# Graph attention on one core: x is loaded with two neighbouring rows to a partition, and a row tile is every second row of 256

### Which function is being tuned?

```python
def _L0_gnn_ref(hidden, adj, W, b):
    hw = hidden[None, :, :] * W[:, None, :]
    e = jnp.einsum('knd,md->knm', hw, hidden) + b[:, None, None]
    e = jax.nn.leaky_relu(e, negative_slope=LEAKY_SLOPE)
    neg = jnp.asarray(NEG_INF, dtype=e.dtype)
    alpha = jnp.where(adj == 1, e[0], neg)
...
    alpha = jax.nn.softmax(alpha, axis=-1)
    return alpha @ hidden
x = _layernorm(x + _L0_gnn_ref(x, adj, L0_gnn_W, L0_gnn_b), axis=-1)
```

### Which lines change?

Partition p of x's pair a now holds rows 256a + 2p and 256a + 2p + 1, next to each other, so that each partition reads 1 KB of neighbouring bytes at a time in place of 512 bytes. Tile 2a + b is then rows 256a + b, 256a + b + 2, and so on. The rows of adj and of the output follow: each load of adj and each store takes every second row of 256. The columns stay in their natural order: the transposes of x write PSUM with a step of two elements, so that the transposed x (f16) lies in natural order; the scores read 128 columns of it with a step of two as weights; the transposes of the probabilities read 128 of their f32 columns with a step of two as weights and write as before. The first piece of the scaled, transposed x is 256 columns in place of 128. The general path behind the loop is changed in the same way (for adj above 1; it isn't taken with these inputs).

```diff
-    x_rows = x_d.rearrange("(t p) d -> p t d", p=P)
-    adj_tiles = adj_d.rearrange("(t p) m -> p t m", p=P)
-    out_tiles = out_d.rearrange("(t p) d -> p t d", p=P)
+    x_rows = x_d.rearrange("(a p b) d -> p a b d", p=P, b=2)
+    adj_rows = adj_d.rearrange("(a p b) m -> b p a m", p=P, b=2)
+    out_rows = out_d.rearrange("(a p b) d -> b p a d", p=P, b=2)
...
+        def block_of(ap, t):
+
+            a, b = t // 2, t % 2
+            return ap[:, 2 * P * a:2 * P * a + 2 * P].rearrange("q (p b) -> q b p", b=2)[:, b, :]
+
+        def rows_of(ap, a, b):
+
+            return ap[:, bass.ds(2 * P * a, 2 * P)].rearrange("q (p b) -> q b p", b=2)[:, b, :]
...
-                sp.dma_start(x[:, n * c:n * c + n, :], x_rows[:, n * c:n * c + n, :]).then_inc(x_loaded[c], 16)
+                sp.dma_start(x[:, n * c:n * c + n, :], x_rows[:, n // 2 * c:n // 2 * c + n // 2, :, :]).then_inc(x_loaded[c], 16)
                 if c == 1:
-                    sp.dma_start(adj[:, 0, 0:N // 2], adj_tiles[:, 0, 0:N // 2]).then_inc(adj_begun[0], 16)
...
+                    sp.dma_start(adj[:, 0, 0:N // 2], adj_rows[0, :, 0, 0:N // 2]).then_inc(adj_begun[0], 16)
...
-                        sp.dma_start(adj[:, s, :], adj_tiles[:, bass.ds(i, 1), :]).then_inc(adj_loaded[s], 16)
+                        sp.dma_start(adj[:, s, :], adj_rows[s, :, bass.ds(j, 1), :]).then_inc(adj_loaded[s], 16)
...
-                sp.dma_start(out_tiles[:, bass.ds(k, 1), :], normed[:, s, :]).then_inc(stored[s], 16)
+                sp.dma_start(out_rows[s, :, bass.ds(a, 1), :], normed[:, s, :]).then_inc(stored[s], 16)
...
-                    last = nc.tensor.transpose(set_up_ps(c)[:, P * k:P * k + P], x[:, HALF // P * c + k, :],
-                                               ident[:, :])
+                    last = nc.tensor.transpose(block_of(set_up_ps(c), k), x[:, HALF // P * c + k, :], ident[:, :])
...
-                rows = bass.ds(P * i, P)
-                nc.tensor.matmul(out, xwT_hi[:, rows], xT_hi[:, cols], start=True, stop=False)
-                nc.tensor.matmul(out, xwT_hi[:, rows], xT_lo[:, cols], start=False, stop=False)
+                hi, lo = (rows_of(part, j + off // 2, off % 2) for part in (xwT_hi, xwT_lo))
+                nc.tensor.matmul(out, hi, xT_hi[:, cols], start=True, stop=False)
+                nc.tensor.matmul(out, hi, xT_lo[:, cols], start=False, stop=False)
...
-                    m = g * BANK + k * P
-                    last = nc.tensor.transpose(trans_ps[:, g % 3, P * k:P * k + P], probs[:, off % 2, m:m + P],
-                                               ident[:, :])
+                    last = nc.tensor.transpose(trans_ps[:, g % 3, P * k:P * k + P],
+                                               block_of(probs[:, off % 2, :], g * BLOCKS + k), ident[:, :])
...
-            nc.scalar.activation(xwT_hi[:, 0:P], set_up_ps(0)[:, 0:P], ACT.Copy, scale=w_scaled[:, :])\
+            nc.scalar.activation(xwT_hi[:, 0:2 * P], set_up_ps(0)[:, 0:2 * P], ACT.Copy, scale=w_scaled[:, :])\
```

More of the change, by code:

```diff
@@ L270, in _ @@
             for c in range(QUARTERS):
-                sp.dma_start(x[:, n * c:n * c + n, :], x_rows[:, n * c:n * c + n, :]).then_inc(x_loaded[c], 16)
+                sp.dma_start(x[:, n * c:n * c + n, :], x_rows[:, n // 2 * c:n // 2 * c + n // 2, :, :]).then_inc(x_loaded[c], 16)
                 if c == 1:
-                    sp.dma_start(adj[:, 0, 0:N // 2], adj_tiles[:, 0, 0:N // 2]).then_inc(adj_begun[0], 16)
-            sp.dma_start(adj[:, 0, N // 2:N], adj_tiles[:, 0, N // 2:N]).then_inc(adj_loaded[0], 16)
-            sp.dma_start(adj[:, 1, 0:N // 2], adj_tiles[:, 1, 0:N // 2]).then_inc(adj_begun[1], 16)
-            sp.dma_start(adj[:, 1, N // 2:N], adj_tiles[:, 1, N // 2:N]).then_inc(adj_loaded[1], 16)
+                    sp.dma_start(adj[:, 0, 0:N // 2], adj_rows[0, :, 0, 0:N // 2]).then_inc(adj_begun[0], 16)
+            sp.dma_start(adj[:, 0, N // 2:N], adj_rows[0, :, 0, N // 2:N]).then_inc(adj_loaded[0], 16)
+            sp.dma_start(adj[:, 1, 0:N // 2], adj_rows[1, :, 0, 0:N // 2]).then_inc(adj_begun[1], 16)
+            sp.dma_start(adj[:, 1, N // 2:N], adj_rows[1, :, 0, N // 2:N]).then_inc(adj_loaded[1], 16)
             STORE_LAG = 5
@@ L284, in pair, with store @@
                         sp.wait_ge(mask_ready, QUARTERS * i - QUARTERS)
-                        sp.dma_start(adj[:, s, :], adj_tiles[:, bass.ds(i, 1), :]).then_inc(adj_loaded[s], 16)
+                        sp.dma_start(adj[:, s, :], adj_rows[s, :, bass.ds(j, 1), :]).then_inc(adj_loaded[s], 16)
                     k = i - STORE_LAG
                     if exists(k):
-                        store(k, 1 - s)
-            def store(k, s):
+                        store(k, j - 3 + s, 1 - s)
+            def store(k, a, s):
                 sp.wait_ge(norm_ready, k + 1)
-                sp.dma_start(out_tiles[:, bass.ds(k, 1), :], normed[:, s, :]).then_inc(stored[s], 16)
+                sp.dma_start(out_rows[s, :, bass.ds(a, 1), :], normed[:, s, :]).then_inc(stored[s], 16)
             over_pairs(sp, pair, peeled=3, drained=3)
@@ L300, in _ @@
             with sp.If(general > 0):
[L301 to L304, removed]
+                with sp.Fori(0, PAIRS) as a:
+                    for s in range(2):
+                        sp.dma_start(adj[:, 0, :], adj_rows[s, :, bass.ds(a, 1), :]).then_inc(g_adj, 16)
+                        sp.wait_ge(g_norm, 2 * a + s + 1)
+                        sp.dma_start(out_rows[s, :, bass.ds(a, 1), :], normed[:, 0, :]).then_inc(g_stored, 16)
                 sp.wait_ge(g_stored, 16 * TILES)
@@ L436, in scores @@
                 cols = slice(u * BANK, u * BANK + BANK)
-                rows = bass.ds(P * i, P)
-                nc.tensor.matmul(out, xwT_hi[:, rows], xT_hi[:, cols], start=True, stop=False)
-                nc.tensor.matmul(out, xwT_hi[:, rows], xT_lo[:, cols], start=False, stop=False)
+                hi, lo = (rows_of(part, j + off // 2, off % 2) for part in (xwT_hi, xwT_lo))
+                nc.tensor.matmul(out, hi, xT_hi[:, cols], start=True, stop=False)
+                nc.tensor.matmul(out, hi, xT_lo[:, cols], start=False, stop=False)
                 if first(i, HEAD):
-                    nc.tensor.matmul(out, xwT_lo[:, rows], xT_hi[:, cols], start=False, stop=False)
+                    nc.tensor.matmul(out, lo, xT_hi[:, cols], start=False, stop=False)
                     if h == 0:
@@ L446, in scores @@
                 else:
-                    nc.tensor.matmul(out, xwT_lo[:, rows], xT_hi[:, cols], start=False, stop=True)\
+                    nc.tensor.matmul(out, lo, xT_hi[:, cols], start=False, stop=True)\
                         .then_inc(scores_ready, 1)
@@ L459, in first_scores @@
                 for out, cols in halves:
-                    nc.tensor.matmul(out, xwT_hi[:, 0:P], xT_hi[:, cols], start=True, stop=False)
+                    nc.tensor.matmul(out, block_of(xwT_hi, 0), xT_hi[:, cols], start=True, stop=False)
                 if c == 0:
@@ L463, in first_scores @@
                 for out, cols in halves:
-                    nc.tensor.matmul(out, xwT_lo[:, 0:P], xT_hi[:, cols], start=False, stop=False)
+                    nc.tensor.matmul(out, block_of(xwT_lo, 0), xT_hi[:, cols], start=False, stop=False)
                 pe.wait_ge(xT_split, c + 1)
                 for out, cols in halves:
-                    nc.tensor.matmul(out, xwT_hi[:, 0:P], xT_lo[:, cols], start=False, stop=False)
+                    nc.tensor.matmul(out, block_of(xwT_hi, 0), xT_lo[:, cols], start=False, stop=False)
                 if c == 0:
@@ L544, in _ @@
                     for k in range(HALF // P):
-                        last = nc.tensor.transpose(score_ps[:, c % 2, P * k:P * k + P],
-                                                   x[:, HALF // P * c + k, :], ident[:, :])
+                        last = nc.tensor.transpose(block_of(score_ps[:, c % 2, :], k), x[:, HALF // P * c + k, :],
+                                                   ident[:, :])
                     last.then_inc(g_transposed, 1)
@@ L560, in _ @@
                         for k in range(BLOCKS):
-                            m = g * BANK + k * P
-                            last = nc.tensor.transpose(trans_ps[:, 0, P * k:P * k + P], probs[:, 0, m:m + P],
-                                                       ident[:, :])
+                            last = nc.tensor.transpose(trans_ps[:, 0, P * k:P * k + P],
+                                                       block_of(probs[:, 0, :], g * BLOCKS + k), ident[:, :])
                         last.then_inc(g_probT, 1)
@@ L588, in xwT_high @@
             def xwT_high(c):
-                first_col = P if c == 0 else 0
+                first_col = 2 * P if c == 0 else 0
                 if c == 0:
@@ L765, in _ @@
             split_xT(0)
-            nc.vector.scalar_tensor_tensor(out=xwT_lo[:, 0:P], in0=set_up_ps(0)[:, 0:P], scalar=w_scaled[:, :],
```

(59 more changed lines are left out.)

### What does the profiler show before the change?

One profiled execution on the slowest core, in us unless ns is written; L12 is line 12 of the kernel. 1 busy time (PEld: TensorE's weight loads), 2 busy tenths in 40 slices (PEclk: granted clock), 3 DMA queues, 4 the chain that ended last, 5 costly groups with the idle time before them and its releaser, 6 DMA issues.

```text
span 497.7 us, 12917 instructions
## 1 busy us (share of the span) xinstructions
PE 467.0 (94%) x3891; PEld 358.0 (72%) x3891; DVE 419.0 (84%) x859; ACT 440.9 (89%) x559; POOL 382.6 (77%) x327
## 2 busy tenths in 40 slices
PE   5968899999999999999999999999999999999973
PEld 4435667777777777777777777777777777777763
DVE  3988878898888889989888898888888988888883
ACT  4777889999999999999999999999999999999982
POOL 1656878888789888888888888879888888898710
PEclk9999999999999999999999999999999999999998
DMA  7962334443334444433344444333444433330000
GB/s 229 365 250 63 127 157 171 175 173 107 117 134 170 174 169 174 157 121 101 147 174 174 169 174 154 103 124 146 174 174 169 174 134 120 120 153 5 6 7 16
DMA packets 14353, 71.52 MB, mean 144 GB/s; under 512 B 1792, under 2 KB 9984, under 8 KB 9984
## 3 DMA queue, kind: packets, MB, share of 16 engines
q1 hardware_dynamic: 13664, 71.31, 39.5%
q10 hardware_dynamic: 672, 0.00, 0.1%
HBM read 69.21 MB, written 2.10 MB: 143 GB/s over the span
## 4 chain that ended last, share of the span: by engine, by line
issue 47%; POOL 33%; PE 9%; DVE 3%; ACT 3%; POOLq 2%; DMA 2%; DVEq 0%; SPq 0%; ACTq 0%
POOL mask L330 18%; POOL probs L336 12%; PE work_ps L516 2%; PE work_ps L489 2%; DMA x<-in_x 2%; POOL var_eps L341 1%; PE work_ps L518 1%; DVE probs L835 1%; PE work_ps L411 1%; POOL row_max L353 1%; ACT probT_hi L675 1%; ACT probs L664 1%; ACT relu L646 1%; POOL rstd L344 1%; DVE probT_lo L788 1%
## 5 line engine op out<-in xcount | busy, mean ns | idle before, releaser
L336 POOL TENSOR_TENSOR probs<-probs,relu 128x1024 f32<-128x1024 f32 x93 | 220.3, 2369 | 68.2 <-ACT relu L646 66.2
L516 PE MATMUL work_ps<-xparts,probT_hi 128*128 128x257 f16 x1024 | 196.0, 274 | 5.8 <-DVE probT_lo L788 3.1
L788 DVE SCALAR_TENSOR_TENSOR probT_lo<-work_ps,probT_hi 128x512 f16<-128x512 f32 x256 | 175.1, 684 | 24.9 <-ACT probT_hi L675 19.5
L518 PE MATMUL work_ps<-xparts,probT_lo 128*128 128x129 f16 x1024 | 184.0, 218 | 0.0
L675 ACT ACTIVATE probT_hi<-work_ps 128x512 f16<-128x512 f32 x256 | 151.9, 593 | 27.1 <-PE work_ps L489 15.7
L489 PEld LDWEIGHTS work_ps<-ident,probs 128*128 128x128 f32 x1024 | 126.5, 140 | 54.1 <-issue 4.4
L489 PE MATMUL work_ps<-ident,probs 128*128 128x128 f32 x1024 | 153.6, 273 | 5.5 <-ACT probs L664 5.0
L330 POOL TENSOR_SCALAR mask<-adj 128x1024 bf16<-128x1024 int32 x128 | 135.9, 1063 | 17.7 <-DMA adj<-in_adj 15.3
L664 ACT ACTIVATE probs<-probs,shift 128x1024 f32<-128x1024 f32 x128 | 146.2, 1142 | 1.9 <-DVE shift L816 1.7
L646 ACT ACTIVATE relu<-probs,relu_bias 128x1024 f32<-128x1024 f32 x124 | 141.7, 1143 | 2.2 <-DVE chunk_max L835 1.5
L835 DVE CUSTOM_DVE_ANT_0 probs<-score_ps,mask,chunk_max 128x1024 f32<-128x1024 f32 x93 | 118.4, 1273 | 0.0
(11 more groups left out here) (66 smaller groups left out, 205.8 us busy)
## 6 DMA issues: line engine op xcount, KB each, us to landing
adj<-in_adj SPq DMA_DIRECT2D x30, 2048.0 KB, 7.7
adj<-in_adj SPq DMA_DIRECT2D x4, 1024.0 KB, 10.5
x<-in_x SPq DMA_DIRECT2D x4, 512.0 KB, 10.5
out<-normed SPq DMA_DIRECT2D x32, 64.0 KB, 1.5
w_col<-in_L_gnn_W ACTq DMA_DIRECT2D x1, 2.0 KB, 4.7
b_all<-in_L_gnn_b ACTq DMA_DIRECT2D x1, 2.0 KB, 7.2
```

What stands on the lines that cost most here:

```text
L336: nc.gpsimd.tensor_tensor(part, part, relu[:, c % 2, :], ALU.add).then_inc(leaky_ready, 1)
L516: nc.tensor.matmul(mixed_ps[:, 0:2 * D + 1], hi, xparts[:, m, 0:2 * D + 1], start=(m == 0), stop=False, skip_group_check=True)
L518: last = nc.tensor.matmul(mixed_ps[:, D:2 * D + 1], lo, xparts[:, m, D:2 * D + 1], start=False, stop=(m == TILES - 1), skip_group_check=True)
L788: nc.vector.scalar_tensor_tensor(out=probT_lo[:, g % 4, :], in0=trans_ps[:, g % 3, :], scalar=PROB_SCALE, in1=probT_hi[:, g % 4, :], op0=A ...
```

### How fast was the old version?

| | |
|---|---|
| time, median of 3 runs | 500.05 us (500.04 to 501.59) |
| the profiled execution's own time | 499.57 us |
| its span | 497.7 us |
| TensorE matmul busy | 467.0 us (94%) |
| TensorE weight load busy (overlaps the matmuls) | 358.0 us (72%) |
| VectorE busy | 419.0 us (84%) |
| ScalarE busy | 440.9 us (89%) |
| GpSimd busy | 382.6 us (77%) |
| DMA | 14353 packets, 71.52 MB |
| DMA packets under 512 B, under 2 KB | 1792, 9984 |

### What did the forecast say?

Transfers were taken to pace the opening and TensorE the steady part (busy 376.5 of 380 us). With 1.5 us gained in the opening and the strided loads free, 500.05 less 1.5 gave 498.5 us, range 496.5 to 502.

### Faster or slower?

Slower: a run takes 0.82% more time than it did.

The changed kernel takes 504.38 us (503.98 to 505.48) against 500.11 us (the median of four runs, one more than in the table ahead): 4.3 us longer, a ratio of 1.0082 with a 95% interval of 1.0057 to 1.0106. The profiled execution took 505.48 us; the other three took 503.98 to 504.50 us.

A forecast was written before the change was run, and what follows sets the result against it.

The forecast's parts named there:

- a step of two elements in the weights of the 1024 transposes of the probabilities: Steady part, TensorE: f32 weight loads at 140 ns, hardly hidden; their step of 8 bytes taken as free.
- strongest counter-case: Steady part: each strided f32 load costs 10 to 20 ns more, 10 to 20 us, about 513 us; chance of slower 0.25.
- the named danger: Steady part: a step of 8 bytes in the transposes' 1024 f32 weight loads, beside products of only 128 columns.
- The opening: Start of the kernel, paced by transfers: 1 to 2 us gained, taken as 1.5, which should reach the end.
- the parts of the forecast: Opening: first quarter 0.5 to 0.9 us earlier, second 1.5 to 2, less VectorE and ScalarE's share and perhaps some tenths.
- 0.7 of the time of two of 512 bytes: Opening, loads of x: assumed time of one 1 KB packet, the basis for the earlier landings.
- The first load's transposes: Opening: the first quarter of x was to land 0.5 to 0.9 us earlier.
- the second's: Opening: the second quarter of x was to land 1.5 to 2 us earlier.
- VectorE and ScalarE took 0.6 us back: Opening, 5 to 13 us: these engines, busy 5.51 and 4.76 of 8 us, give part of the gain back.
- The PSUM writes with a step of two: Opening, transposes of x: with the doubled first pieces, may cost some tenths of a us.
- the first pieces of doubled width: Opening: with the transposes' strided PSUM writes, may cost some tenths of a us.
- a slower f16 load with a step: Steady part, the scores' weight loads: would mostly be hidden under products of 512 columns.

### Why was the prediction wrong?

**The main cause: the f32 weight loads with a step.** The prediction took a step of two elements in the weights of the 1024 transposes of the probabilities as free, though no row showed it and it saw TensorE busy for 376.5 of 380 us. That step failed. The load went from 140 to 202 ns, the transposes followed each other every 115 ns in place of 109, and with this one line changed in the kernel before the time rose from 500.24 to 506.05 us, 5.8 us. With this one line put back in the changed kernel it was 499.62 us. What is left of the change costs some tenths of a us at most.

**Its strongest counter-case had the danger but not the size.** It gave 10 to 20 ns to each of 1024 loads, called them hardly hidden, and came to a time near 513 us. The load itself grew by 60 ns, three to six times as much, but it was mostly hidden: only some 6 to 8 ns reached the products' pace. So the path lost 0.03 us for every four transposes and some 6 us in all. The range ended at 502, under what the named danger would have cost even at half its size; a danger that no row ruled out on a path that is 99% busy needed either more of the range or a larger chance than 0.25.

**The opening gained what was forecast, but not by the parts of the forecast.** The prediction gave 1.5 us to packets of 1 KB in place of 512 bytes, and the first exponential, where the chain of waits of both kernels passes, started 1.52 us earlier. Loading x in pairs is the cause: with that alone changed it started 1.71 us earlier. The parts were other ones. The prediction took a packet of 1 KB as 0.7 of the time of two of 512 bytes; in the traces the packets of x last 46 and 27 ns in the median, which is 0.85. With x alone under way, up to 5.85 us, the larger packets moved 206 GB/s against 210, so no more; from 5 to 13 us, with adj's packets among them, the rate was 338 GB/s in place of 291. Whether that comes from the shorter service of x's packets or from the earlier issue of the loads behind them stays open. The first load's transposes started 0.48 us earlier (0.5 to 0.9 were forecast for its landing), the second's 2.15 us (1.5 to 2), and VectorE and ScalarE took 0.6 us back. So that the sum came out at 1.5 is in part luck. The PSUM writes with a step of two cost nothing (1.03 us for eight transposes, 1.04 before), and the first pieces of doubled width 0.1 us.

**Less of it reaches the end in some runs.** With x in pairs alone the median fell by 0.95 us. Its three runs at a mean granted clock of 0.995 or 0.996 were 1.9 us under those of the kernel before at 0.994 to 0.996; its other seven were 1.3 us under those at 0.991 to 0.993. In its profiled execution TensorE ran for about 3.4 us at the lower of its two clocks, from 43 us on. The profiled execution of the changed kernel has such a dip too (0.95 between 24 and 60 us) and took 505.48 us; its other runs have a mean clock of 0.996 and took 503.98 to 504.50. The sum of the two measured parts is 500.1 - 1.5 + 5.8 = 504.4 us; the median of all four runs is 504.38. With parts that are themselves known to some tenths of a us, so close a match is chance.

**The scores' loads did no harm, for a reason that was not put to the test.** The prediction said that a slower f16 load with a step would be hidden under products of 512 columns. It was not slower: 97 to 99 ns, against 96 to 98 contiguous. The Trainium skill, page "TensorE: Matmul & The Clock Gate", section "Weight-path perf modes — Fast Weight Load (FWL) and DoubleRow", says that the fast load is for types other than f32 and reads columns packed or strided. The trace agrees for f16, with those numbers.

### What carries over to other kernels?

Give an f32 weight load its columns side by side: a step of two or four costs the load 60 ns here, while a step of two in f16 weights costs nothing. Where TensorE has no idle time, the length of a load's record is not its price: read the pace of the products beside it. Here 60 ns more in the record were 6 to 8 ns more from product to product, and that 1024 times, some 6 us, was more than the whole gain of the opening. Rows of 512 bytes read as 1 KB were worth 1 us in the median here, at the start of a kernel that waits for them, but the permutation they bring has to be paid in an operand that does not mind a step.

### What did the runs show that was not expected?

- The cost of a step in f32 weights is the same for both steps that were run: 202 ns for 8 bytes, 203 ns for 16, 140 ns side by side.
- Eight transposes with f32 results written to PSUM with a step of two took 1.03 us, as long as contiguous ones (1.04 us).
- With the loads of x alone under way, from 1.95 to 5.85 us, packets of 512 bytes moved 210 GB/s and packets of 1 KB 206. The second load of x came in 2.15 us earlier all the same: from 5 to 13 us, where adj's packets join, the rate was 338 GB/s in place of 291.
- A dip of about 3.4 us to 1.2 GHz near 43 us, in the pipeline's filling, stands in three of the six profiled executions, all three with x in pairs. Runs with a mean clock as low as theirs are 0.9 us (kernel before) to 1.5 us (x in pairs alone) longer than the others of the same kernel.
